# Two-layer linear-attention block: the first layer's head masks made on ScalarE instead of GpSimd

## The diff under test

The function that makes the masks moves from GpSimd's program to ScalarE's. For each first-layer item it is two operations of 128x4 (one per 128 features): head indicator times the item's reciprocal sum, as an activation with a scale per partition where it was a product with two factors. In ScalarE's equal steps it stands right behind the copy of the turned keys (`exp_k_turned`) of the same item; in the start-up it stands behind that copy or one or two operations later. Waits and semaphores are the same. In GpSimd's equal steps it stood first.

```diff
@@ ScalarE @@
+            def k_scaled_heads(a):
+                if a.layer == 0:
+                    j, p = a.index, a.parity
+                    if j == 0:
+                        act.wait_ge(const_in, 16)
+                    act.wait_ge(k_rsum_ready, j + 1)
+                    if not a.first_two:
+                        act.wait_ge(att_e_ready, j - 1)
+                    for c in range(C):
+                        last = nc.scalar.activation(part(k_mask[p], c, HC[0]), head_ind[:, 0:HC[0]], ACT.Copy,
+                                                    scale=k_rsum[p][:, c:c + 1])
+                    last.then_inc(k_mask_ready, 1)
...
                 v_masked(at(0), 0)
                 exp_k_turned(at(0))
                 x_normalise(at(3))
+                k_scaled_heads(at(0))
...
                 exp_k_turned(at(3))
                 g_high(at(0))
+                k_scaled_heads(at(3))
                 exp_q(at(3))
...
                 exp_k_turned(at(4))
                 exp_q_turned(at(4))
+                k_scaled_heads(at(4))
...
                 exp_k_turned(at(5))
                 exp_k(at(6))
+                k_scaled_heads(at(5))
...
                 do(exp_k_turned, item(s, 5))
+                do(k_scaled_heads, item(s, 5))
                 do(exp_k, item(s, 4))
@@ GpSimd @@
-            def k_scaled_heads(a):
-                if a.layer == 0:
...
-                    for c in range(C):
-                        last = pool.tensor_scalar(part(k_mask[p], c, HC[0]), head_ind[:, 0:HC[0]], k_rsum[p][:, c:c + 1], 1.0,
-                                                  ALU.mult, ALU.mult)
-                    last.then_inc(k_mask_ready, 1)
...
                 x_power(at(4))
-                k_scaled_heads(at(0))
                 x_variance(at(5))
...
                 film_scale(at(1))
-                k_scaled_heads(at(3))
                 film_shift(at(1))
...
                 normalise_y(at(3))
-                k_scaled_heads(at(5))
                 film_scale(at(3))
 
             def step(s):
 
-                do(k_scaled_heads, item(s, 4))
                 do(x_power, item(s, 1))
                 do(y_power, item(s, 6))
```

More of the change, by code:

```diff
@@ L693, in first_steps @@
                 x_normalise(at(4))
+                k_scaled_heads(at(1))
                 turned_z_high(at(3))
@@ L706, in first_steps @@
                 load_embedding(1, 2)
+                k_scaled_heads(at(2))
                 out_weights_high(0)
@@ L748, in first_steps @@
                 load_group(9)
+                k_scaled_heads(at(6))
                 exp_k(at(7))
@@ L956, in first_steps @@
                 x_power(at(4))
-                k_scaled_heads(at(0))
                 x_variance(at(5))
                 add_out_bias(at(2))
-                k_scaled_heads(at(1))
                 x_variance(at(6))
@@ L966, in first_steps @@
                 add_out_bias(at(4))
-                k_scaled_heads(at(2))
                 y_power(at(0))
@@ L983, in first_steps @@
                 x_power(at(8))
-                k_scaled_heads(at(4))
                 normalise_y(at(2))
```

## What the kernel has to compute

```python
xn = _ln(x, ln_w, ln_b)
q = xn @ Wq + bq
k = xn @ Wk + bk + (1.0 - src_mask) * -1000000.0
q = jax.nn.softmax(q.reshape(b, t, h, dh), axis=-1)
k = jax.nn.softmax(k.reshape(b, t, h, dh), axis=1)
v = ((xn @ Wv + bv) * src_mask).reshape(b, t, h, dh)
att = jnp.einsum('bnhd,bnhl->bhdl', k, v)
y = jnp.einsum('bnhd,bhdl->bnhl', q, att).reshape(b, t, d)
emb_out = (jax.nn.silu(emb) @ W_emb + b_emb)[:, None, :]
scale, shift = jnp.split(emb_out, 2, axis=2)
hh = _ln(y, ln2_w, ln2_b) * (1.0 + scale) + shift
return x + jax.nn.silu(hh) @ W_out + b_out
```

## Where the time went without the edit

| what | value |
|---|---|
| time, median of 3 runs | 281.1 us (279.55 to 281.65) |
| profiled execution, its time / its span | 281.14 us / 279.3 us |
| busy: TensorE / VectorE | 263.0 us (94%) / 264.4 us (95%) |
| busy: ScalarE / GpSimd | 217.3 us (78%) / 217.5 us (78%) |
| chain that ended last | PE 32%, POOL 31%, issue 19%, DVE 11% |

### Profiler output for the unedited kernel

How to read it: one execution, slowest core, us unless ns; L and a number is a source line. 1 busy time by engine, 2 the same in 40 slices (tenths; PEclk the granted TensorE clock), 3 DMA queues, 4 the chain that set the end, 5 groups by cost and what they waited for, 6 DMA issues and landing times.

```text
span 279.3 us, 8950 instructions
## 1 busy us (share of the span) xinstructions
PE 263.0 (94%) x2772; PEld 190.2 (68%) x2772; DVE 264.4 (95%) x872; ACT 217.3 (78%) x497; POOL 217.5 (78%) x296
## 2 busy tenths in 40 slices
PE   3999999999999999999999999999999999999664
PEld 1657766667687677767677777777777777786543
DVE  3799999999999999999999999999999999999983
ACT  3387888768787778888799989999999999697320
POOL 1158699999999999999999888888898886694230
PEclk9999999999999999999999999999999999999979
DMA  7995368955755875593569774885865699866763
GB/s 228 306 372 186 96 151 164 207 105 150 122 120 126 133 133 116 115 134 60 124 136 127 120 146 116 115 152 116 133 120 130 139 156 149 167 176 162 174 189 115
DMA packets 84929, 41.77 MB, mean 150 GB/s; under 512 B 65617, under 2 KB 79121, under 8 KB 84882
## 3 DMA queue, kind: packets, MB, share of 16 engines
q1 hardware_dynamic: 78514, 34.12, 62.0%
q10 hardware_dynamic: 6368, 7.08, 8.3%
HBM read 21.68 MB, written 4.29 MB: 93 GB/s over the span
## 4 chain that ended last, share of the span: by engine, by line
PE 32%; POOL 31%; issue 19%; DVE 11%; DMA 2%; ACT 2%; POOLq 1%; DVEq 0%; SPq 0%; ACTq 0%
PE ps_qv L1800 9%; POOL y_z L908 7%; POOL h_half L241 6%; POOL x_all L939 6%; PE ps_k L1781 5%; POOL h L246 4%; POOL y_rstd L883 4%; PE ps_eo L1835 4%; PE ps_y L1927 3%; POOL x_rstd L874 3%; PE ps_eq L1880 2%; PE ps_eo L1818 2%; PE ps_eq L1899 1%; PE ps_k L1835 1%; DVE x_stats L1180 1%
## 5 line engine op out<-in xcount | busy, mean ns | idle before, releaser
L1800 PE MATMUL ps_qv<-w_hi,zt_hi 128*128 128x512 f16 x128 | 48.8, 381 | 0.3 <-DVE w_lo L1129 0.2
L1800 PE MATMUL ps_qv<-w_lo,zt_hi 128*128 128x512 f16 x128 | 48.5, 379 | 0.0
L1800 PE MATMUL ps_qv<-w_hi,zt_lo 128*128 128x512 f16 x128 | 48.5, 379 | 0.0
L939 POOL TENSOR_TENSOR x_all<-x_all,row_b 128x512 f32<-128x512 f32 x32 | 41.1, 1287 | 0.3 <-ACT z L536 0.2
L883 POOL TENSOR_TENSOR y_rstd<-y_ve,neg_half 128x2 f32<-128x2 f32 x32 | 22.5, 703 | 24.2 <-DVE y_ve L1378 24.2
L908 POOL TENSOR_SCALAR y_z<-y_n,y_neg,y_rstd 128x256 f32<-128x256 f32 x64 | 37.0, 587 | 2.9
L241 POOL TENSOR_TENSOR h_half<-y_z,film_ab 128x512 f32<-128x512 f32 x30 | 38.4, 1279 | 0.2
L536 ACT ACTIVATE z<-x_all,x_shift,x_rstd 128x256 f32<-128x256 f32 x64 | 34.7, 596 | 2.3 <-DVE x_shift L1211 2.2
L874 POOL TENSOR_TENSOR x_rstd<-x_ve,neg_half 128x2 f32<-128x2 f32 x32 | 24.0, 750 | 15.9 <-DVE x_ve L236 13.5
L246 POOL TENSOR_TENSOR h<-h_half,film_ab 128x512 f32<-128x512 f32 x28 | 35.7, 1274 | 0.2
L628 ACT ACTIVATE eq_t<-ps_eq 128x512 f32<-128x512 f32 x32 | 19.1, 596 | 21.1 <-PE ps_eq L1880 21.1
(11 more groups left out here) (119 smaller groups left out, 696.6 us busy)
## 6 DMA issues: line engine op xcount, KB each, us to landing
film_ab<-film_rows SPq DMA_DIRECT2D x32, 256.0 KB, 3.5
out<-x_all SPq DMA_DIRECT2D x16, 256.0 KB, 3.2
m_row<-mask_rows SPq DMA_DIRECT2D x30, 128.0 KB, 3.5
x_all<-in_x ACTq DMA_DIRECT2D x6, 512.0 KB, 6.2
x_all<-in_x ACTq DMA_DIRECT2D x4, 256.0 KB, 5.7
wemb<-in_w_emb SPq DMA_DIRECT2D x4, 256.0 KB, 6.8
wemb<-in_w_emb ACTq DMA_DIRECT2D x4, 256.0 KB, 4.0
w_raw<-in_w_in ACTq DMA_DIRECT2D x1, 768.0 KB, 7.9
```

Source lines behind the costliest of these rows:

```text
L939: pool.tensor_tensor(by_token(sequence_of(a)), by_token(sequence_of(a)), row_b[a.layer][:, bo:bo + D].unsqueeze(1).to_broadcast([P, T, D]) ...
L1800: last = mm(part(ps_qv, t, BANK), zz[p][:, (t * C + c) * P:(t * C + c + 1) * P], w[l][:, c * W + D:(c + 1) * W], start=(n == 0), stop=(n = ...
```

## A guess before measuring

TensorE was taken to set the pace in the steady steps, busy 20.00 of 20 us. Sum: 281.1 - 0.7 (start-up) + 0.3 (second layer's weights) = 280.7 us, range 278.8 to 282.8 us; within 1% had chance 0.75.

## On the chip

The kernel now needs 0.81% less time.

The changed kernel takes 278.06 us (median of 13 runs, 277.57 to 279.56) where the kernel before takes 281.03 us beside it (13 runs). The ratio is 0.9919, interval 0.9900 to 0.9937. Part of the difference of the medians, 2.97 us, is TensorE's granted clock: in the profile of before it fell in the tail, and in that of after it did not. At full clock, here a mean granted clock of at least 0.998 over the execution, the median is 277.99 us after (8 runs) and 279.80 us before (21 runs, made beside the experiments), with a lower one 278.92 us (5) and 280.80 us (14). At an equal clock the change brings 1.8 to 1.9 us.

A forecast was written before the change was run, and what follows sets the result against it.

The forecast's parts named there:

- The steady steps give nothing: First layer's steady steps, about 7.5 us each: TensorE, busy 20.00 of 20 us, sets the pace, so no gain expected.
- The pair on ScalarE takes 0.45 us a sequence and fits into its wait for TensorE: Steady steps: two activations of 0.2 to 0.25 us each fit into ScalarE's 1.27 us wait for TensorE's turned queries.
- The fear that a later tanh would hold up VectorE's gate in each step: Strongest way to slower: VectorE waits 0.3 us anew in 13 steps, giving 285.0 us; slower by over 1% had chance 0.13.
- The start-up can give back at most 1.5 us, TensorE's idle time there, and I take 0.7 us: Between 40 and 80 us, the only place for a gain: TensorE idles 0.41 + 1.10 us; 0.7 us taken as returned.
- the chain of waits through GpSimd: Start-up, 40 to 80 us: waits run through GpSimd, where the masks of sequences 3 to 5 take 1.9 us.
- The steps with the second layer's weights cost 0.3 us, since ScalarE has less room: Steps with the second layer's weights: a loss of 0.3 us set against the start-up gain, ScalarE having less room.
- 281.1 us as the start: Time of the whole kernel before the change, from which the forecast's gain and loss were counted.

## Review

### Why the prediction was too small

The main cause of the measured gain is that VectorE is held less by GpSimd. Three of VectorE's operations, the low part of z (`z_lo`), the negated mean (`y_neg`) and the shift of x (`x_shift`), can be kept back until a long GpSimd operation beside them has ended: a `y_neg` of 0.16 us took up to 1.12 us, and ended 0.02 to 0.03 us behind GpSimd's. With the masks off GpSimd, its long operations lie earlier against VectorE's, and the held time between 20 and 145 us, what these three took over their usual lengths, fell from 5.9 to 3.6 us. TensorE, which waited for VectorE's scaled attention (`att_e`), came out 1.98 us ahead of the kernel before, gained at three places.

Two changed kernels show it; their times are medians of the executions at full clock, a mean granted TensorE clock of at least 0.998. With as many idle products and their waits put back on GpSimd, the masks left on ScalarE, the kernel took 279.7 us against 279.8 us before and 278.0 us with the change: it is GpSimd's time that counts, not who makes the mask. With the masks left on GpSimd and only `y_neg` put into a form that is not held, it took 278.8 us: holds taken away alone give time back.

Point by point:

- *The steady steps give nothing.* Right: each start of TensorE set beside its twin in before, its lead does not move between 71 and 122 us.
- *The pair on ScalarE takes 0.45 us a sequence and fits into its wait for TensorE.* Right, with some luck in the price: one operation took 0.28 us, not 0.2 to 0.25, but two overlap and the pair took 0.47 us. ScalarE's waits for the turned queries between 20 and 145 us shrink from 14.7 to 9.8 us. With spare operations on ScalarE alone the kernel took 280.9 us (ratio to before 1.0016, 0.9990 to 1.0042), and with no masks on any engine 277.9 us at full clock, as with the change. The fear that a later tanh would hold up VectorE's gate in each step did not come true: such a wait stands once, with 0.9 us, as one of 0.5 us did before.
- *The start-up can give back at most 1.5 us, TensorE's idle time there, and I take 0.7 us.* This is the step that failed, in its size and in the path behind it. The start-up gave all of it: TensorE's lead grew from 0.14 to 1.63 us between 50 and 71 us. The ceiling was right and the half was a guess. The prediction followed the chain of waits through GpSimd, counted what the masks of three sequences took there, 1.9 us, and put nothing down for VectorE's operations being stretched. What ended TensorE's waits was `att_e`, and what made that late was mostly VectorE's stretched `y_neg` and `z_lo` (0.56 us ahead of one `att_e`, 0.38 us ahead of the next); VectorE's wait ahead of `att_e`, while GpSimd still made the mask, was 0.24 us, once. The stretched operations stood in the trace of before, as durations of 0.72 and 1.04 us where 0.16 and 0.66 us are usual, and I did not look for them.
- *The steps with the second layer's weights cost 0.3 us, since ScalarE has less room.* Wrong in sign. One wait of TensorE there did grow, for `y_n`, from 0.2 to 0.6 us, but the next turn of queries gained 0.63 us: ahead of it an `x_shift` of 128x2 took 1.18 us before and 0.54 us after, and a `z_lo` 1.59 us before and 1.37 us after. The net is 0.35 us gained.
- *281.1 us as the start.* That median is of runs most like those in which the clock fell in the tail. The trace of before had such a fall, that of after had none, and it is worth about 1 us: 280.8 us against 279.8 us in the runs of before whose clock is on record. At an equal clock the change brings 1.8 to 1.9 us; the rest of the 3.0 us between the medians is how often the clock fell. That I cannot ascribe to the masks: the lower clock stands in 5 of 13 runs with the change and in 14 of those 35 runs of before.

The two terms account for 1.4 us of the 2.6 us by which 280.7 us was too high (0.8 us for the start-up, 0.65 us for the weights). The other 1.2 us are the start, whose 281.1 us lies 1.3 us above the 279.8 us of full clock.

What stays open: why the clock falls in some executions and not in others, how much of the gain one could have by placing GpSimd's long operations so that no `z_lo` and no `x_shift` meets them, and how GpSimd's time divides into its products and the waits in front of them. None of these was tried.

### What to carry to other kernels

Before pricing work on GpSimd by its own durations, look at VectorE's rows for the spread of one operation: where the maximum is several times the median, and the long ones end together with a GpSimd operation, freeing or delaying GpSimd can change VectorE in a way that no semaphore shows. A small product with a constant can be written as a reduction, which was not held here in 32 of 32 cases. Price a hold by the wait of the bottleneck engine behind it and not by the sum of held time: the reduction removed as much held time as the change and gained about half. Where TensorE's small waits name an engine whose own operations are stretched, all of its idle time in the stretch can come back, as it did here with 1.5 of 1.5 us in the start-up.

### What the runs showed of the hardware

The hold works both ways: GpSimd's variance of 128x2, 0.19 us as a rule, took 0.5 to 0.6 us when it began while a `z_lo` was running. Its row at the place where `z_lo` of before ran to 70.41:

```profile
69.95 0.51 POOL L236 TENSOR_SCALAR x_ve<-x_mv 128x2 f32<-128x2 f32 x1
```

It ends at 70.46, 0.05 us behind the `z_lo`. GpSimd's power of 128x2, 0.70 us, held none of them so: a `y_neg` from 69.03 to 69.19 in after ran its usual 0.16 us beside one from 68.92 to 69.62, and the eleven `z_lo` between 153 and 230 us of after, each beside such a power, took 0.66 us. The longest mask operation of before, 831 ns where the median is 263 ns, is a hold too: it ran from 116.38 to 117.21, beside a `z_lo` from 116.42 to 117.08. An operation of ScalarE on 128x4 takes 282 to 315 ns, no less than one of 64x128 (0.27 us), and two in a row 0.47 us.

TensorE's granted clock in the tail. Windows (length, then busy us of PE, PEld, DVE, ACT, POOL; clock, DMA share, GB/s) of before:

```profile
262.00:268.00 6.00, 2.80 (x24) 2.05 (x22) 5.51 (x18) 1.20 (x2) 4.18 (x6) 1.00 0.81 179
268.00:273.00 5.00, 4.01 (x22) 3.25 (x23) 3.84 (x7) 1.18 (x2) 0.00 (x0) 0.66 0.63 210
```

and of after at the same work:

```profile
259.50:265.50 6.00, 2.97 (x24) 2.18 (x24) 5.70 (x18) 0.83 (x2) 4.03 (x6) 1.00 0.74 175
265.50:270.00 4.50, 2.92 (x23) 2.29 (x24) 4.24 (x7) 1.79 (x4) 0.16 (x1) 1.00 0.84 262
```

TensorE was busy for about half of the first window in both. In before the clock then fell from 2.4 to 1.2 GHz for part of the second (0.66 on average), and the output product there took 0.42 us a matmul; in after it stayed at 2.4 GHz (1.00), with 0.27 us.
